# GpSimd's first product of a tile ahead of the rounding of the tile behind it, with weight residues made from PSUM copies and four tiles normalised in the last expert units

**Trace summary.** One profiled execution on the slowest core, in us unless ns is written; L12 is line 12 of the kernel. 1 busy time (PEld: TensorE's weight loads), 2 busy tenths in 40 slices (PEclk: granted clock), 3 DMA queues, 4 the chain that ended last, 5 costly groups with the idle time before them and its releaser, 6 DMA issues.

```text
span 393.0 us, 5131 instructions
## 1 busy us (share of the span) xinstructions
PE 314.2 (80%) x1421; PEld 145.6 (37%) x1438; DVE 275.3 (70%) x519; ACT 199.8 (51%) x247; POOL 230.3 (59%) x237
## 2 busy tenths in 40 slices
PE   2966999999999599867598689787986986897533
PEld 1332555455555244323143234233432432343110
DVE  5696877678987476678668766966796687666510
ACT  4723558687864365163663456355536634555200
POOL 2564446877884933475656657575766566566310
PEclk9999999999999989999899899899899898999676
DMA  7697576652327411214432532344244314331240
GB/s 299 210 349 281 204 248 230 230 195 83 100 63 258 172 40 46 56 40 94 94 82 67 120 72 79 92 94 92 61 115 94 82 40 93 67 80 39 69 80 27
DMA packets 54612, 47.50 MB, mean 121 GB/s; under 512 B 46847, under 2 KB 46847, under 8 KB 52288
## 3 DMA queue, kind: packets, MB, share of 16 engines
q1 hardware_dynamic: 50272, 33.87, 31.3%
q0 software_dynamic: 4320, 13.40, 10.1%
HBM read 28.35 MB, written 9.20 MB: 96 GB/s over the span
## 4 chain that ended last, share of the span: by engine, by line
POOL 36%; issue 25%; DVE 15%; PE 12%; DMA 8%; ACT 1%; POOLq 1%; DVEq 1%; SPq 1%
POOL w_both L416 15%; PE banks L501 8%; DMA xg<-in_x,gather_at 5%; DVE raw L948 5%; POOL raw L423 5%; POOL w_both L410 5%; POOL out L429 4%; POOL raw L375 2%; PE banks L576 1%; DVE x_sb L851 1%; POOL raw L341 1%; DVE bn L856 1%; POOL var_eps L338 1%; POOL xg L316 1%; DMA raw<-x_rows 1%
## 5 line engine op out<-in xcount | busy, mean ns | idle before, releaser
L501 PE MATMUL banks<-w_both,turned 128*128 x456 | 106.8, 384 | 7.2 <-DVE w_both L812 2.8
L576 PE MATMUL banks<-tern,w_both 128*128 128x512 bf16 x255 | 71.1, 432 | 43.1 <-DVE raw L978 34.1
L416 POOL TENSOR_TENSOR w_both<-raw 128x1024 f32<-128x1024 f32 (+1 forms) x32 | 74.9, 2340 | 41.4 <-DVE raw L948 41.4
L953 DVE TENSOR_REDUCE raw<-w_both 128x1 f32<-128x1024 f32 x32 | 38.9, 1216 | 55.8 <-POOL w_both L416 55.8
L556 PE MATMUL banks<-tern,raw 128*128 128x512 bf16 x241 | 62.5, 394 | 4.3 <-DVE raw L948 2.5
L501 PEld LDWEIGHTS banks<-w_both,turned 128*128 128x128 f16 x456 | 44.9, 98 | 56.1 <-issue 13.6
L718 ACT ACTIVATE w_both<-w_both,magic,raw 128x1024 f32 (+1 forms) x32 | 38.0, 1233 | 52.8 <-DVE raw L967 52.8
L565 PE MATMUL banks<-tern,raw 128*128 128x512 bf16 x256 | 60.5, 379 | 2.2 <-DVE raw L940 2.2
L730 ACT ACTIVATE raw<-raw 128x1024 f32<-128x1024 f32 x32 | 33.6, 1049 | 53.3 <-DVE raw L940 53.3
L576 PEld LDWEIGHTS banks<-tern,w_both 128*128 128x128 bf16 x256 | 26.3, 107 | 83.4 <-issue 39.9
L329 POOL DMA_INDIRECT x_rows<-x_sb,scatter_at x19 | 20.4, 1072 | 42.2 <-DVE x_sb L861 40.8
(11 more groups left out here) (107 smaller groups left out, 375.2 us busy)
## 6 DMA issues: line engine op xcount, KB each, us to landing
raw<-x_rows SPq DMA_DIRECT2D x16, 257.5 KB, 2.9
raw<-in_ctx SPq DMA_DIRECT2D x4, 1024.0 KB, 7.1
raw<-in_L_ffn_gate_w SPq DMA_DIRECT2D x4, 1024.0 KB, 8.4
raw<-in_L_ffn_val_w SPq DMA_DIRECT2D x4, 1024.0 KB, 5.2
raw<-in_L_ffn_out_w SPq DMA_DIRECT2D x4, 1024.0 KB, 5.3
raw<-in_L_ffn_gate_b SPq DMA_DIRECT2D x1, 1024.0 KB, 6.1
raw<-in_L_ffn_val_b SPq DMA_DIRECT2D x1, 1024.0 KB, 7.1
w_both<-w_both SPq DMA_TRANSPOSE x32, 3.2
```

The source lines that it names most:

```text
L416: nc.gpsimd.tensor_tensor(z[:, t % 2, 2 * D * c:2 * D * c + width], g_sb[:, c, 0:width], v_sb[:, c, 0:width], ALU.mult).then_inc(z_made, 1)
L501: last = nc.tensor.matmul(acc[:, :], a[:, k * P:(k + 1) * P], flat(w[:, bass.ds(e4 + k, 1), :]), start=(k == 0 and i == 0), stop=(k == KD ...
L576: last = nc.tensor.matmul(o_ps, ziT[:, k, :], tern[:, 2 * G + k, :], start=(k == 0), stop=(k == G - 1))
L953: v.tensor_reduce(col(t, 5 + c), z[:, t % 2, 2 * D * c:2 * D * (c + 1)], AX.X, ALU.max, apply_absolute_value=True).then_inc(zmax_made, 1)
```

**Old kernel.**

| | before |
|---|---|
| time, median of 3 | 396.05 us |
| the profiled execution: its time, its span | 394.75 us, 393.0 us |
| PE busy | 314.2 us (80%) |
| DVE busy | 275.3 us (70%) |
| POOL busy | 230.3 us (59%) |
| ACT busy | 199.8 us (51%) |
| mean granted clock of TensorE | 0.947 |
| chain that ended last | POOL 36%, issue 25%, DVE 15%, PE 12%, DMA 8% |
| its largest line | POOL w_both L416 (`z_pair`) 15% |

**Reference program.**

```python
def bit_linear(x, w, b):
    gamma_x = clip(max(abs(x), axis=-1), 1e-05)
    x_dq = clip(round(x * 127 / gamma_x), -128, 127) * gamma_x / 127
    gamma_w = clip(mean(abs(w)), 1e-05)
    w_dq = clip(round(w / gamma_w), -1, 1) * gamma_w      # ternary weights
    return x_dq @ w_dq.T + b

def xattn(h, token_ids, W):          # four experts by token id, W[e] is 512 x 512
    g = silu(h @ W[e].T); u = h @ W[e].T
    return (g * u) @ W[e].T           # e = min(clip(token, 0, 24999) // 6250, 3)

def ffn(x):                           # 512 -> 2048 -> 512
    return bit_linear(silu(bit_linear(x, gate_w, gate_b)) * bit_linear(x, val_w, val_b), out_w, out_b)

x = x + tanh(g_xattn) * xattn(layernorm(x), tokens, ctx)    # 2048 tokens of 512
x = x + tanh(g_ffn) * ffn(layernorm(x))
```

**Patch.** In GpSimd's FFN program the first pair of tile t is multiplied before the unshift of tile t - 1, and GpSimd unshifts half 1 while ScalarE unshifts half 0, between its two roundings. The products of tile 0 and the last roundings of weights move into the end of the units' program. Four tiles, not three, are loaded and normalised in the last units. At the start, ScalarE copies six weight pairs into PSUM, and VectorE makes the residues from the copies; residues, transposes and products of the first units come in another order (unit 1 has buffers of its own). The diff, cut to its core:

```diff
...
-    EARLY = 3
+    EARLY = 4
...
-    SUMMED = (0, 2, 4, 6, 8, 11, 13, 14, 15, 16, 18, 20, 21, 21, 21, 21, 21, 21, 21)
-    ROUNDED = (0, 0, 0, 0, 0, 0, 2, 4, 6, 8, 8, 10, 12, 14, 16, 18, 20, 22, 24)
-    SIGNED = (0, 0, 0, 0, 0, 0, 1, 3, 5, 7, 8, 9, 11, 13, 15, 17, 19, 22, 24)
+    SUMMED = (0, 0, 2, 5, 8, 11, 13, 14, 15, 16, 18, 20, 21, 21, 21, 21, 21, 21, 21)
+    ROUNDED = (0, 0, 0, 0, 0, 0, 2, 4, 6, 8, 8, 10, 12, 14, 16, 18, 20, 20, 20, 22, 24)
+    SIGNED = (0, 0, 0, 0, 0, 0, 1, 3, 5, 7, 8, 9, 11, 13, 15, 17, 19, 20, 20)
...
+    COPIED = (1, 2, 4, 3, 5, 6)
+    PIECES = E * KD // 2
+    LOW_DVE = (E - 1) * KD // 2
...
-        hT_hi, hT_lo, guT_hi, guT_lo = (turned[:, i, :] for i in range(4))
+        hTs = [(turned[:, 0, :], turned[:, 1, :]), tuple(tern[:, 2 * G + i, :].bitcast(f16) for i in (4, 5))]
+        guT_hi, guT_lo = turned[:, 2, :], turned[:, 3, :]
...
+        def a_of(j):
+
+            return bank[7] if isinstance(j, int) and j == 1 else a_ps
+
+        def hT_of(j):
+            return hTs[isinstance(j, int) and j == 1]
+
+        w_pair = [banks[:, 4:6, :], banks[:, 2:4, :], banks[:, 6:8, :], banks[:, 4:6, :],
+                  banks[:, 4:6, :], banks[:, 6:8, :]]
...
             turn_x(0)
             turn_x(1)
             stored_units(UNITS)
-            for t in range(EARLY, XT):
-                load_rows(t)
-                load_tokens(t)
             for t in range(TILES + 1):
...
-            w_low((E - 1) * KD // 2)
             for j in range(UNITS + 2):
-                rounds = range(ROUNDED[j - 1], ROUNDED[j]) if 1 <= j < UNITS else range(0)
-                for p in rounds[:1]:
+                rounds = range(ROUNDED[j - 1], ROUNDED[j]) if j >= 1 else range(0)
+                early_rounds = 1 if j < UNITS else 0
+                for p in rounds[:early_rounds]:
                     round_pair(p)
+                if j == UNITS + 1:
+                    pool.wait_ge(y_done, UNITS)
+                    z_pair(0, 0)
                 if j >= 2:
                     scatter(j - 2)
                 if j + 4 < UNITS:
                     gather(j + 4)
+                if j < 2:
+
+                    pool.wait_ge(h_made, j + 3)
+                    w_low(LOW_DVE + j)
                 if j + 3 < UNITS:
                     unit_rstd(j + 3)
                 if 1 <= j < UNITS + 1:
                     name(j - 1)
                 if j == EARLY_SLOT:
                     tile_rstd(0, EARLY)
-                if j == 0:
-                    w_low((E - 1) * KD // 2 + 1)
-                for p in rounds[1:]:
+                if j == UNITS + 1:
+                    z_pair(0, 1)
+                for p in rounds[early_rounds:]:
                     round_pair(p)
...
             def unshift_z(t):
 
-                pool.wait_ge(zq_made[0], t + 1)
+                pool.wait_ge(zq_made[1], t + 1)
                 if t >= 1:
-                    pool.wait_ge(z_turned[0], 16 * t)
-                nc.gpsimd.tensor_scalar(zi[:, 0:H // 2], zq[:, 0:H // 2], magic[:, 1:2], one[:, 0:1],
-                                        ALU.add, ALU.mult).then_inc(zi_made[0], 1)
-
-            def z_pair(t, c, width=2 * D):
-                pool.wait_ge(s_made, 2 * t + c + 1)
-                pool.wait_ge(v_made, 2 * t + c + 1)
-                nc.gpsimd.tensor_tensor(z[:, t % 2, 2 * D * c:2 * D * c + width], g_sb[:, c, 0:width],
-                                        v_sb[:, c, 0:width], ALU.mult).then_inc(z_made, 1)
+                    pool.wait_ge(z_turned[1], 16 * t)
+                nc.gpsimd.tensor_scalar(zi[:, H // 2:H], zq[:, H // 2:H], magic[:, 1:2], one[:, 0:1],
+                                        ALU.add, ALU.mult).then_inc(zi_made[1], 1)
...
-            pool.wait_ge(y_done, UNITS)
             for t in range(TILES):
-                if t >= 1:
+                if t >= 2:
                     z_pair(t - 1, 1)
-                if t == 1:
-                    tile_rstd(3, 1)
                 if t >= 2 and t % 2 == 0 and t + 3 < TILES:
                     tile_rstd(t + 2, 2)
                 if t >= 3:
                     store(t - 3)
                 if t == 1:
                     pool.wait_ge(bias_scaled, 1)
-                    add_bias(0)
-                    add_bias(1)
-                if 1 <= t < TILES - 1:
-                    add_bias(t + 1)
                 if t >= 1:
+                    add_bias(t - 1)
+                if t >= 1:
+                    z_pair(t, 0)
                     unshift_z(t - 1)
-                z_pair(t, 0)
             z_pair(TILES - 1, 1, D)
+            add_bias(TILES - 1)
             for t in range(TILES - 3, TILES):
...
-            slot(0, before=False)
+
+            def turn_second():
+                pe.wait_ge(hTlo_made, 1)
+                turn_h(1)
+
+            slot(0, before=False, after=False, between=turn_second)
...
-            for p in range(E * KD // 2):
-                w_high(p)
-            for p in range((E - 1) * KD // 2, E * KD // 2):
+            def w_copy(p):
+
+                if p == 2:
+                    act.wait_ge(places_read, 1)
+                elif p == 5:
+                    act.wait_ge(gu_made, 2)
+                elif p == 3 or p == 4:
+                    act.wait_ge(wlo_made, 1 if p == 3 else 4)
+                nc.scalar.activation(flat(w_pair[p]), flat(raw[:, 2 * G + 2 * p:2 * G + 2 * p + 2, :]),
+                                     ACT.Copy, scale=W_SCALE).then_inc(w_copied, 1)
+
+            def w_scale(p):
+
                 act.wait_ge(whi_made, p + 1)
                 w = flat(raw[:, 2 * G + 2 * p:2 * G + 2 * p + 2, :])
                 nc.scalar.activation(w, w, ACT.Copy, scale=W_SCALE).then_inc(w_scaled, 1)
 
+            w_high(0)
+            w_high(1)
+            w_copy(0)
+            w_high(2)
+            w_high(3)
+            w_copy(1)
+            w_high(4)
+            w_high(5)
+            w_copy(3)
+            w_high(6)
+            w_copy(2)
+            w_high(7)
...
-                first_sign = 0 if sums or j >= EARLY_SLOT + 2 else 1
+                first_sign = 0 if sums or j >= EARLY_SLOT else 1
                 if j >= 1:
                     gu_hi(j - 1)
+                for p in sums[:j > 1]:
+                    sum_abs(p)
+                for p in signs[:first_sign]:
+                    sign_pair(p)
+                if j == 0:
+                    h_hi(1)
+                    w_scale(7)
+                silu(j)
+                if 0 < j < UNITS - 1:
+                    h_hi(j + 1)
+                if j == 0:
+                    w_copy(4)
+                if j == 1:
+                    w_copy(5)
+                for p in sums[j > 1:]:
+                    sum_abs(p)
                 if j >= EARLY_SLOT + 2:
                     x_round(j - EARLY_SLOT - 2)
                     x_unshift(j - EARLY_SLOT - 2)
-                for p in sums[:1]:
-                    sum_abs(p)
-                for p in signs[:first_sign]:
-                    sign_pair(p)
...
-                act.wait_ge(zq_made[1], t + 1)
+                act.wait_ge(zq_made[0], t + 1)
                 if not start:
-                    act.wait_ge(z_turned[1], 16 * t)
-                nc.scalar.activation(zi[:, H // 2:H], zq[:, H // 2:H], ACT.Identity, bias=magic[:, 1:2]).then_inc(zi_made[1], 1)
+                    act.wait_ge(z_turned[0], 16 * t)
+                nc.scalar.activation(zi[:, 0:H // 2], zq[:, 0:H // 2], ACT.Identity, bias=magic[:, 1:2]).then_inc(zi_made[0], 1)
 
...
                 silu_gate(t, 0)
                 if before:
                     z_round(t - 1, 0, start)
+                    unshift_z(t - 1, start)
                     z_round(t - 1, 1, start)
-                    unshift_z(t - 1, start)
                 silu_gate(t, 1)
...
-            ffn_slot(0, before=False)
+            silu_gate(0, 0)
+            x_round(2)
+            x_unshift(2)
+            sign_pair(20)
+            sign_pair(21)
+            silu_gate(0, 1)
+            sign_pair(22)
+            sign_pair(23)
             act.wait_ge(y_done, UNITS)
...
+                dve.wait_ge(w_copied, COPIED[p])
+                v.scalar_tensor_tensor(flat(w_lo[:, 2 * p:2 * p + 2, :]), flat(w_pair[p]), 1.0,
                                        flat(w_hi[:, 2 * p:2 * p + 2, :]), ALU.mult, ALU.subtract).then_inc(wlo_made, 1)
...
+            w_low(0)
+            w_low(1)
             padding_before()
-            scatter_places()
             unit_stats(0)
             norm(0)
             unit_stats(1)
-            w_low(0)
+            scatter_places()
             h_low(0)
             norm(1)
-            w_low(1)
+            w_low(2)
+            h_low(1)
+            w_low(3)
             unit_stats(2)
             dve.wait_ge(tanh_made, 1)
             v.tensor_scalar(y_scale[:, :], tanh_g[:, 0:1], 1 / (GU_SCALE * W_SCALE), None, ALU.mult).then_inc(yscale_made, 1)
-            w_low(2)
...
```

(119 more changed lines are left out.)

**Predicted.** The prediction took one loop of waits through GpSimd to pace the FFN tiles; 32 us there, about 2 at the start and 1 at the handover made 396 - 35 = 361 us, range 354 to 372.

**After the run.** Change in run time: -13.6%.

| | before | after |
|---|---|---|
| time, median | 395.85 us (394.51 to 396.24) | 340.76 us (339.90 to 344.86) |
| ratio to before | | 0.864 (0.858 to 0.870) |
| the profiled execution: its time, its span | 394.75, 393.0 us | 344.86, 342.8 us |
| PE, DVE, ACT, POOL busy | 314.2, 275.3, 199.8, 230.3 us | 302.0, 270.8, 205.2, 227.8 us |
| mean granted clock of TensorE | 0.947 | 0.964 |

The medians are of four executions; a fifth after, of 342.48 us, counts in the ratio, which is one of means. The profiled execution is the slowest after. The span fell by 50.2 us. TensorE's busy time fell by 12.2 us at the same count of records (1421), the mean granted clock being 0.964 and not 0.947, and that of the other engines moved by 2.5 to 5.4 us: mostly waits went, not work. The chain now runs through TensorE.

A forecast was written before the change was run, and what follows sets the result against it.

The forecast's parts named there:

- one loop of waits through GpSimd: Gated FFN, sixteen tiles: this loop, no engine's own throughput, sets 13.5 us a tile; multiplying first takes 4.85 us out.
- the rival that made the kernel slower: FFN: early product waits for silu and value half until rounding is done; 14 x 1.2 added, 412 us; slower 0.04.
- The pace of a tile: FFN: 11.0 us a tile where fourteen now average 13.3, giving 14 x 2.3 = 32 us.
- friction: FFN tile: allowance that takes the loop's about 10.5 us to 11.0, with VectorE at about 10.1 and TensorE 10.4.
- fourteen intervals: FFN: fourteen tiles averaging 13.3 us counted as gaining 2.3 us each, 32 us.
- one more ScalarE operation (about 1.2): FFN loop: added because GpSimd now unshifts the half that is rounded last, about 1.2 us a tile.
- the prediction's sum: FFN loop's other side: 13.5 - 4.85 (product 2.36, maximum 1.22, value half 1.27) + 1.2 = 9.9 us plus hops, about 10.5.
- The handover: From expert units to FFN: 1 us comes back, with the fourth tile normalised early.
- The start: First units: TensorE waits 1.95 us for a weight residue that VectorE makes late; about 2 us come back.

**Why the direction was right and the size too small.**

The forecast was 361 us, 354 to 372; the time is 340.8 us, outside the range.

**The cause, as forecast.** The prediction said that one loop of waits through GpSimd paces the FFN, because GpSimd did the unshift of the tile behind ahead of the first product of the tile ahead, and that multiplying first takes that product, its maximum and the second value half out of the loop. That is the main cause of the result: with the one line moved in the kernel before, and nothing else, it takes 355.4 us in place of 395.5 (40.1 us of the 55), and with that line alone put back in the kernel after it takes 420.7 us. Idle time ahead of GpSimd's products fell from 41.4 to 2.5 us, so the rival that made the kernel slower, an early product that still waits for the rounding, did not come. The size was short: this order was forecast at 32 us, of 35 in all, and gave 40.1.

**The pace of a tile: near, in part by luck.** Forecast 11.0 us, a sum of 10.5 and "friction"; measured 10.70 after, and 10.66 with the order alone. TensorE takes over where the loop lets go: with the order alone it is busy for 20.90 of two tiles' 21.42 us. In the kernel after it is busy 10.44 us a tile. The prediction had 10.4 for it, from the one row of two that read 10.39; the other read 12.15. Forecast 32 us for fourteen tiles, measured 36.1 us; the friction did not show.

**How often the loop turns: one turn missed.** The prediction counted fourteen intervals and left the end as it was. The last tile goes through the same loop: from the rounding of tile 14 to that of tile 15 the kernel before took 11.21 us, the kernel with the order alone 8.35, the kernel after 8.63. That is 2.6 to 2.9 us of the 4.0 us gained behind tile 14.

**The added ScalarE work: mis-sized, without effect here.** The prediction gave the changed half "one more ScalarE operation (about 1.2)". It puts two more ahead of GpSimd's unshift, 2.3 us, as the 15.9 us a tile show with the order put back. With 2.3 for 1.2 the prediction's sum, 13.5 - 4.85 + 2.3, is 11.0 us before any hop, more than the 10.70 measured, so the rest of the loop is shorter than it had it; by what was not measured. The swap of halves, which brings these operations, does not speed up the tiles: 10.66 us without it, 10.70 with it.

**The handover: forecast 1 us, measured 5.9.** That is the difference between the kernel with the order alone (355.4 us) and the kernel after with its start put back (349.6 us); the halves, the fourth early tile, ScalarE's order, the place of the normalisation and the later roundings are all in it. From the last product of the units to the first rounding of tile 0 the profiles have 18.5 us in the kernels with the old handover and 14.6 in those with the new one, 3.9 us. The rest lies in the last units: TensorE idles there for 3.8 us at a stretch in the kernel before, and for 2.75 us with the new handover and the old start, and in both its next product takes 4.45 us and not 2.76. Moving VectorE's normalisation of tile 0 behind the unit's work, alone, changed nothing (ratio 1.003, 0.999 to 1.006), because ScalarE's sign of weights ahead of the silu holds the unit up by itself. Which part of the new handover is worth what stays open.

**The start: forecast 2 us, measured 6 to 9.** In proportion this step and the handover failed most. The prediction took the one TensorE wait of 1.95 us for a residue as the price. The start put back alone costs 8.8 us against the first measurement of the kernel after (340.8 us), 6.1 against the second (343.4 us). By the profiles 4.5 us of it are there when tile 0 is first rounded; 1.2 to 2.9 us lie behind the last tiles, in the length of TensorE's last products, and are not shown to belong to the start.

It is ScalarE's copies into PSUM that pay. With residues made from SBUF in the new order the kernel takes 6.3 us more, and tile 0 is rounded 4.8 us later. 2.1 us of that are there at the first normalisation: the issue of the first gather takes GpSimd 3.23 us and not 1.15, beside residues that read two tensors in SBUF. How the rest builds up over the units was not followed.

The Trainium skill says in "GPSIMD Engine Reference", section 1 (Specifications), that GpSimd's SBUF interfaces are shared with VectorE and contend with VectorE instructions that have two SBUF inputs. The trace agrees: 3.23 against 1.15 us for one issue, with the same 2.34 and 2.36 us of residues beside it.

The kernel before did not pay at that gather, since it makes its residues later; it paid in the next units:

```profile
12.19 1.15 POOL L316 DMA_INDIRECT xg<-in_x,gather_at  x1 [8.97 <-DVE gather_at L802]
...
19.17 1.06 POOL L338 TENSOR_TENSOR var_eps<-mean_var,halves 128x1 f32<-128x1 f32 x1
...
23.50 1.14 POOL L338 TENSOR_TENSOR var_eps<-mean_var,halves 128x1 f32<-128x1 f32 x1 [2.62 <-DVE mean_var L832]
...
25.23 2.13 POOL L364 TENSOR_TENSOR w_both<-raw,w_both 128x1024 f16<-128x1024 f32 x1
...
27.52 1.01 POOL L316 DMA_INDIRECT xg<-in_x,gather_at  x1 [0.17 <-issue]
...
33.59 0.69 DVE L828 BATCH_NORM_STATS2 bn<-xg 128x6 f32<-128x512 f32 x1 [3.41 <-DMA xg<-in_x,gather_at]
...
35.13 0.66 PE L508 MATMUL banks<-ident,gu_sb 128*128 128x128 f32 x4 [2.05 <-DVE gu_sb L840]
```

Two additions on one column took 1.06 and 1.14 us beside VectorE's residues, and 0.18 us elsewhere. GpSimd's own residue (25.23) stands ahead of a gather (27.52). VectorE waits 3.41 us for that gather with the second unit's gated product behind it in its program, and TensorE 2.05 us for that product, before it comes to the 1.95 us that the prediction counted. The third unit's silu starts at 40.99 us in the kernel before and at 35.77 or 34.04 us in the two profiles after. The new order without the copies has it at 38.63 us too, but nothing of that is left when tile 0 is rounded (168.02 us, against 167.68 with the whole start put back).

Together: 40.1 us for the order, 5.9 for the handover with the halves, 6 to 9 for the start make 52 to 55 us. The forecast's 35 us had 32, 1 and 2 in these places, so of the 17 to 20 us that it missed 8 lie in the order, 5 in the handover and 4 to 7 in the start.

**What to carry to other kernels.**

Where two engines idle in turn, write the loop as a list of what waits for what, and look for an operation that is in it by program order alone; moving that one line was worth 10% here, and the same line back in the changed kernel cost 80 us. Count the turns to the last tile, the drained one included, and count every operation between a releaser's start and its waiter. Before you price a change of operands by the one wait at its end, look at the short operations beside it on the other engines: here an addition on one column took 1.1 us in place of 0.2 on GpSimd. Look too for a transfer that is issued late, and for what stands behind its wait.

**What the runs showed of the hardware.**

The issue of an indirect gather on GpSimd can be held up by VectorE: one took 3.23 us beside two VectorE operations with two SBUF inputs (2.34 us together), and 1.15 us beside two of the same length with one input in PSUM. GpSimd's large products in the FFN keep their 2.34 to 2.38 us beside VectorE's operations there, which read one tensor in SBUF and one in PSUM, or one alone.

TensorE's granted clock was lower in tiles in which it had idled longer. It was 1.00 in the kernel after, in its tiles of 10.6 and 11.0 us. In the kernel before it was 1.00 in a tile with an idle stretch of 1.31 us and 0.87 in the next, with one of 2.90 us. In the changed kernel with the unshift put back ahead of the product it was 0.79 over this tile (stretch, length, busy and count of PE, PEld, DVE, ACT, POOL, clock, DMA share, GB/s), where TensorE idles 3.69 us at a stretch and its next eight matmuls take 3.57 us, not 1.89:

```profile
256.96:272.86 15.90, 12.21 (x46) 4.84 (x44) 9.85 (x17) 6.91 (x7) 9.08 (x7) 0.79 0.33 74
267.37 3.57 PE L600 MATMUL banks<-tern,w_both 128*128 128x512 bf16 x8 [3.69 <-DVE raw L1044]
```
